# Key parts through DRAM, shared middle and low parts, and value products in groups of four in a pipelined cross-attention kernel

**Profile.** The page is one execution under the profiler, slowest core; times in us unless marked ns, Lnnn a source line. Parts: engine busy times, 40 slices in busy tenths (PEclk is TensorE's granted clock), DMA queues, the critical chain, the costliest instruction groups (busy, mean ns, idle before and its releaser), DMA issues. The chain is left out here.

```text
span 4138.4 us, 119122 instructions
## 1 busy us (share of the span) xinstructions
PE 3703.7 (89%) x45824; PEld 2658.9 (64%) x45824; DVE 3290.0 (79%) x7238; ACT 2310.4 (56%) x5089; POOL 1311.2 (32%) x1898
## 2 busy tenths in 40 slices
PE   4788999999999999999999999999999999999986
PEld 3456666666676666666666667666667666666654
DVE  3588888888888888888888888888888888888763
ACT  0345565555565555566555556555556555556653
POOL 2432333332333332333332233333233333233210
PEclk9999999999999999999999999999999999999997
DMA  2223233333223333323333223333322333332321
GB/s 68 64 65 77 59 80 85 84 86 78 70 67 84 85 85 78 73 63 85 85 86 84 70 64 80 85 84 86 78 70 67 84 85 85 78 73 64 85 73 43
DMA packets 226039, 315.09 MB, mean 76 GB/s; under 512 B 141814, under 2 KB 150888, under 8 KB 225372
## 3 DMA queue, kind: packets, MB, share of 16 engines
q1 hardware_dynamic: 225628, 308.59, 30.6%
HBM read 159.63 MB, written 6.55 MB: 40 GB/s over the span
## 5 line engine op out<-in xcount | busy, mean ns | idle before, releaser
L1841 ACT ACTIVATE prob<-unit 128x400 f32<-128x400 f32 x3072 | 1424.3, 502 | 886.2 <-PE unit L1529 780.6
L2033 DVE TENSOR_REDUCE mx<-rowmax 128x1 f32<-128x481 f32 (+3 forms) x2496 | 1548.6, 648 | 251.7 <-PE rowmax L1498 243.7
L1529 PE MATMUL unit<-q_stack,k_stack 128*128 128x200 bf16 x6144 | 919.4, 259 | 128.2 <-PEq L2360 123.8
L1498 PE MATMUL rowmax<-khi,q_rows 128*128 128x481 bf16 (+3 forms) x2496 | 878.7, 386 | 77.2 <-DVE mx L2033 74.0
L1529 PEld LDWEIGHTS unit<-q_stack,k_stack 128*128 128x128 bf16 x6144 | 541.4, 101 | 459.3 <-issue 240.7
L1540 PE MATMUL pv_acc<-prob,v_aug 128*9 128x100 f32 x24576 | 721.5, 254 | 13.0 <-ACT prob L1841 12.4
L1540 PEld LDWEIGHTS pv_acc<-prob,v_aug 128*9 128x9 f32 x24576 | 490.1, 91 | 265.9 <-issue 158.8
L1498 PEld LDWEIGHTS rowmax<-khi,q_rows 128*128 128x128 bf16 (+1 forms) x2496 | 248.4, 105 | 272.3 <-DVE mx L2033 133.3
L2281 POOL TENSOR_TENSOR kf<-kf,khi 128x481 f32<-128x481 f32 (+1 forms) x192 | 213.3, 1111 | 470.9 <-ACT kf L1809 466.3
L2269 POOL TENSOR_TENSOR stat_cross<-stat_cross,minus_half 100x1 f32<-100x1 f32 x96 | 53.1, 553 | 641.3 <-DVE stat_cross L1969 641.3
L2285 POOL TENSOR_TENSOR klo<-kf,kmid 128x481 bf16<-128x481 f32 (+1 forms) x192 | 212.1, 1105 | 15.4
(11 more groups left out here) (190 smaller groups left out, 6234.5 us busy)
## 6 DMA issues: line engine op xcount, KB each, us to landing
ctxT<-in_ctxT SPq DMA_DIRECT2D x160, 722.0 KB, 5.4
k_stack<-khi SPq DMA_DIRECT2D x1536, 45.1 KB, 2.1
k_stack<-kmid SPq DMA_DIRECT2D x1024, 45.1 KB, 2.1
k_stack<-klo SPq DMA_DIRECT2D x512, 45.1 KB, 2.1
ctxN<-in_ctx_main SPq DMA_DIRECT2D x32, 704.0 KB
q_stack<-q_parts SPq DMA_DIRECT2D x768, 12.5 KB
q_stack<-mrow SPq DMA_DIRECT2D x128, 0.8 KB
x<-in_x SPq DMA_DIRECT2D x32, 50.0 KB
```

The lines of the kernel that those rows point to most:

```text
L1498: mm(rowmax[0:w, n % 2, 0:cw], flat[:, t * P:t * P + w], kpart[L, "hi"][:, at:at + cw], start=True, stop=True).then_inc(sem(f"max{L}_score ...
L1529: last = mm(unit[:, u % 2, i * 2 * T:(i + 1) * 2 * T], k_stack[:, p, at:at + P], qs[:, 2 * p * T:2 * (p + 1) * T], start=True, stop=True)
L1841: nc.scalar.activation(prob[u % PROBS][:], unit[:, u % 2, 0:GROUP * T], ACT.Exp, scale=scale).then_inc(sem(f"prob{L}"), 1)
L2033: v.tensor_reduce(mx[L][0:w, t, s:s + 1], rowmax[0:w, n % 2, 0:K_CUTS[s][1]], AX.X, ALU.max).then_inc(sem(f"max{L}_read"), 1)
```

**Old kernel.**

- median of 3 runs: 4142.92 us (4142.09 to 4147.89)
- profiled execution, its own time: 4142.89 us
- span in the trace: 4138.4 us
- TensorE matmul busy: 3703.7 us, 89%
- VectorE busy: 3290.0 us, 79%
- ScalarE busy: 2310.4 us, 56%
- GpSimd busy: 1311.2 us, 32%
- share of the 16 DMA engines, queue q1: 30.6%, 308.59 MB

**Task.**

```python
# x: (32, 100, 128), ctx: (32, 1444, 128), 16 heads of width 8
q = heads(x @ Wq); k = heads(ctx @ Wk); v = heads(ctx @ Wv)
att = softmax(q @ k.T / sqrt(8))        # 16 x 100 x 1444 per batch, twice
out = merge(att @ v) @ Wo
```

**Patch.** Each layer's three key parts are written to DRAM once (`park_keys`), and the stack is filled from there, both pairs of a group of heads in one transfer (24 transfers a layer instead of 48). The middle and low parts of both layers share one buffer each. The ring of probability buffers grows from six to nine, and value products are issued four units at a time instead of three. The table of places of all iterations is new; of it only parts of the loop's are shown, and the last three places of TensorE's `cross2` are those of `pv2T`, `o2T` and `out2`. In the loop's table the first numbers of a stream are its own ticks, the second the places that they get.

```diff
-PROBS = 6
-PV_UNITS = 3
+KSTACKED = 16 * len(TERMS)
+PROBS = 9
+PV_UNITS = 4
...
     "loop": {
         "tensor": {
             "prep1": (
                 [0.1, 1.2, 45, 47, 49, 52, 54, 56],
-                [0.556, 3.39, 24.257, 26.751, 35.307, 81.8, 101.197, 107.916]),
+                [0.556, 1.679, 14.642, 37.196, 57.582, 85.22, 92.778, 106.926]),
             "pv1": (
-                [3.35, 6.2, 9.05, 11.9, 14.75, 17.6, 20.45, 23.3, 26.15, 29, 31.85, 34.7, 37.55, 40.4, 43.25, 46.1],
+                [4.3, 8.1, 11.9, 15.7, 19.5, 23.3, 27.1, 30.9, 34.7, 38.5, 42.3, 46.1],
...
             "cross2": (
...
-                112.12, 113.453, 114.127]),
+                106.755, 111.175, 116.039, 116.714]),
...
         "vector": {
             "cross2": (
                 [0.4, 115, 116.3, 119.5],
-                [0.625, 110.726, 112.822, 116.338]),
+                [0.625, 109.728, 115.408, 117.215]),
...
             "cross1": (
-                91.578, 94.438, 99.923, 107.47, 109.419, 110.101, 111.81, 112.428, 113.348]),
+                87.599, 90.01, 102.013, 105.847, 106.528, 108.407, 109.499, 111.07]),
...
-        kpart = {(L, n): sb(f"k{n}{L}", [P, S], BF16) for L in (1, 2) for n in ("hi", "mid", "lo")}
+        kpart = {(L, "hi"): sb(f"khi{L}", [P, S], BF16) for L in (1, 2)}
+        for n in ("mid", "lo"):
+            kpart[1, n] = kpart[2, n] = sb(f"k{n}", [P, S], BF16)
...
+        k_dram = {L: nc.dram_tensor(f"k_parts{L}", (3, D, S), BF16).ap() for L in (1, 2)}
...
+                    def park_keys(L):
+                        for n, part in enumerate(("hi", "mid", "lo")):
+                            sp.wait_ge(*nth(f"k{L}_{part}", 3))
+                            sp.dma_start(k_dram[L][n], kpart[L, part][:]).then_inc(sem(f"k{L}_parked"), 16)
+
                     def stack_keys(L, g):
 
                         for t, (kp, _) in enumerate(TERMS):
-                            for p in (2 * g, 2 * g + 1):
-                                sp.dma_start(k_stack[16 * t:16 * t + 16, p, :],
-                                             kpart[L, kp][16 * p:16 * p + 16, :]).then_inc(sem(f"k{L}_stacked{g}"), 16)
+                            part = k_dram[L][("hi", "mid", "lo").index(kp)]
+                            src = part[32 * g:32 * (g + 1)].rearrange("(p r) s -> r p s", r=16)
+                            sp.dma_start(k_stack[16 * t:16 * t + 16, 2 * g:2 * g + 2, :], src).then_inc(sem(f"k{L}_stacked{g}"), 16)
...
                         stack_queries(1)
+                        yield 58
+                        park_keys(1)
                         yield LAST
                         sp.wait_ge(*nth("q1_stacked", STACKED))
+                        sp.wait_ge(*nth("k1_parked", 48))
...
                             yield 77.7 + 11.4 * g
-                            for part in ("hi", "mid", "lo"):
-                                sp.wait_ge(*nth(f"k1_{part}", 3))
+                            sp.wait_ge(*nth("k1_parked", 48))
...
+                    def keys2():
+                        yield 105
+                        park_keys(2)
+                        yield LAST
+                        sp.wait_ge(*nth("k2_parked", 48))
...
                                 other(act, "maxima2", "max2_read", MSTEPS)
-                                for g in range(4):
-                                    other(act, "cross2", f"k2_stacked{g}", STACKED)
                                 other(act, "prep1", "k1_lo", 3)
...
                         pool_eng.wait_ge(*nth(f"k{L}_hi", n + 1))
+                        if L == 2 and n == 0:
+                            other(pool_eng, "prep1", "k1_parked", 48)
```

More of the change, by code:

```diff
@@ L161 @@
             "prep1": (
-                [0.2, 5, 50],
-                [1.2, 1.8, 5.688]),
+                [0.2, 5, 50, 58],
+                [1.2, 1.8, 6.885, 14.085]),
             "stacks1": (
                 [77.7, 89.1, 100.5, 111.9],
-                [22.716, 29.916, 37.717, 44.916]),
+                [27.125, 30.725, 34.325, 37.925]),
             "maxima1": (
                 [19.85, 32, 44.15, 56.3],
-                [37.117, 52.117, 53.092, 60.917]),
+                [41.525, 46.13, 53.092, 60.917]),
         },
@@ L201 @@
                 [1.8, 58.5],
-                [1.19, 2.434]),
+                [1.19, 4.159]),
             "local": (
@@ L233 @@
             "prep1": (
-                [0.2, 5, 50],
-                [1.2, 4.336, 44.775]),
+                [0.2, 5, 50, 58],
+                [1.2, 2.743, 45.278, 52.478]),
             "cross1": (
                 [14, 98],
-                [9.05, 85.901]),
+                [8.626, 86.163]),
+            "maxima1": (
+                [19.85, 32, 44.15, 56.3],
+                [35.469, 55.281, 75.962, 84.963]),
             "stacks1": (
                 [77.7, 89.1, 100.5, 111.9],
[L241 to L244, removed]
+                [58.087, 61.687, 68.762, 72.362]),
+            "keys2": (
+                [105],
+                [65.287]),
         },
@@ L288 @@
                  45.35, 50, 66, 69, 72, 73.8, 75.6, 77.4, 78.2, 79.7, 81.2, 82.7, 87],
[5 rows of a table removed]
[5 rows of a table added]
             "prep1": (
                 [0.6, 46, 48, 50, 53, 55, 57],
[1 row of a table removed]
[1 row of a table added]
             "local": (
                 [2, 29, 31, 34.5, 36.5, 38.5, 40.5, 41, 43, 45, 47, 49, 51, 68],
-                [7.281, 32.146, 34.141, 38.784, 40.681, 42.718, 45.256, 45.816, 47.259, 49.233, 50.503, 52.065,
-                 53.626, 74.763]),
+                [6.857, 33.315, 35.213, 39.473, 41.835, 43.702, 45.787, 46.347, 48.407, 49.677, 50.947, 52.508,
+                 54.07, 75.092]),
             "keys2": (
                 [98.7, 100.7, 102.7],
-                [48.125, 54.536, 58.633]),
+                [30.143, 60.697, 63.975]),
         },
         "vector": {
+            "prep1": (
+                [1.8, 58.5],
+                [2.176, 54.775]),
             "local": (
@@ L318 @@
                  39.65, 41, 42.35, 43.7, 44.375, 45.05, 46.4, 47.75, 49.1, 50.45, 51.8, 56.525],
[4 rows of a table removed]
[4 rows of a table added]
             "cross1": (
                 [50, 52, 54, 56, 57, 59, 60, 62, 64, 67.5, 71, 72.8, 74.6, 76.4, 78.5, 85, 89, 90, 92, 94, 96.5],
[2 rows of a table removed]
[2 rows of a table added]
         },
         "gpsimd": {
+            "prep1": (
+                [6, 47, 49, 51],
+                [2.743, 10.563, 19.821, 26.945]),
             "local": (
                 [3, 5.5, 8, 14, 16, 18, 20, 22, 24, 26, 28, 33.8, 35.8, 37.2, 37.8, 39.2, 39.8, 41.2, 42.5, 60],
[L331 to L335, removed]
+                [5.791, 8.626, 10.013, 14.161, 16.255, 18.413, 22.722, 24.13, 25.537, 29.846, 31.345, 38.35, 40.261,
+                 41.294, 42.579, 43.612, 44.664, 45.697, 47.434, 68.072]),
+            "cross1": (
+                [58, 61, 91],
+                [52.654, 54.88, 82.899]),
             "keys2": (
                 [99.5, 101.5, 103.5],
[L338 to L341, removed]
+                [58.087, 61.894, 65.171]),
         },
@@ L348 @@
                 [0]),
-            "prep1": (
-                [0.2, 5, 50],
-                [1.2, 16.8, 53.27]),
             "stacks2": (
                 [7, 12.5, 24, 30, 35.5, 47],
-                [1.8, 9, 18.939, 26.738, 31.666, 46.07]),
+                [1.2, 8.4, 17.393, 20.993, 29.835, 50.435]),
+            "cross1": (
+                [14, 98],
+                [12, 105.385]),
+            "prep1": (
+                [0.2, 5, 50, 58],
+                [12.6, 13.2, 43.235, 54.035]),
             "maxima2": (
                 [22.55, 36.5, 50.45, 64.4],
[L357 to L360, removed]
+                [16.793, 27.872, 40.628, 57.946]),
             "stacks1": (
                 [77.7, 89.1, 100.5, 111.9],
-                [60.47, 73.83, 85.323, 94.964]),
+                [59.821, 72.665, 87.41, 99.959]),
             "maxima1": (
                 [19.85, 32, 44.15, 56.3],
-                [67.67, 81.03, 92.523, 102.164]),
+                [70.797, 81.176, 94.538, 103.559]),
+            "keys2": (
+                [105],
+                [91.01]),
         },
@@ L490 @@
                  39.65, 41, 42.35, 43.7, 44.375, 45.05, 46.4, 47.75, 49.1, 50.45, 51.8, 56.525],
[8 rows of a table removed]
[4 rows of a table added]
         },
         "gpsimd": {
+            "local": (
[3 rows of a table added]
             "prep1": (
                 [6, 47, 49, 51],
-                [3.044, 11.462, 14.368, 28.965]),
-            "local": (
[3 rows of a table removed]
[1 row of a table added]
             "cross1": (
                 [58, 61, 91],
[1 row of a table removed]
[1 row of a table added]
             "keys2": (
                 [99.5, 101.5, 103.5],
[1 row of a table removed]
[1 row of a table added]
         },
@@ L520 @@
                 [0]),
+            "prep1": (
+                [0.2, 5, 50, 58],
```

(111 more changed lines are left out.)

**Predicted.** The prediction took TensorE to bound the loop's 28 full iterations. Its terms, -28 + 12 - 2, gave about -18 us, shaded to -15: 4128 us, range 4090 to 4162.

**Outcome.** Run time went down by 2.5%.

The kernel after takes 4040.34 us (median of 4 runs, 4036.01 to 4040.51) against 4142.51 us before: a ratio of 0.9746, 95% interval 0.9732 to 0.976. That is 102 us less, and 50 us under the low end of the forecast.

The account below looks back on a forecast made before the run.

Parts of the forecast that it names:

- the price of a group: TensorE's value products in groups of four: 24 instead of 32 entries per batch at 0.11 us each, 28 us less.
- Waits that the prediction put at nothing: TensorE in the loop: only 3.4 us waited for ScalarE's probabilities from 1000 to 2000 us, so hardly any wait removed.
- one drain: The third drain, after the loop: its plan is 2 us shorter.
- The tail: End of each iteration: query rows ahead of the normalising give back about 0.8 us in 28 iterations, 22 us, 12 counted.
- SyncE has slack: Key transfers: parking adds six, those to the stack halve, and SyncE has slack ahead of the scores; no time counted.
- The buffers: Probability buffers in the loop: three more remove hardly any wait on TensorE; no time counted.
- The strongest way to slower: Loop: serial tail counts in full, parked keys delay stack or queries 1 us per iteration; 28 + 22 - 28, 4165 us.

**Why the gain was nearly seven times the one foretold.**

**The main cause.** The prediction was 15 us less, and 102 us less was measured. TensorE bounds the loop before and after (it is busy 92% and 93% of it), and it got faster mainly because the fp32 value products interrupt its other work less often: 678 unbroken runs of them in the program instead of 932, 21 in a turn of the loop instead of 29. Splitting the groups in halves, with the new order, the nine buffers and the keys' way through DRAM all kept, made 960 runs and took 4142.1 us, as much as the kernel before (4142.5), against 4040.3 us for the kernel after; its waits were those of the kernel after.

How much of the 102 us the fewer runs bring is known between two bounds. A run costs 0.21 us in TensorE's own steps, as read in the traces, and 254 fewer of them are 54 us. Splitting the groups cost 0.36 us a run in the whole time, and by that they are 92 us. The higher bound counts what clock and waits did with the number of runs. The kernel with halved groups has 28 runs more than the kernel before and shorter waits, and takes the same time, so the new order may have a cost of its own that hides in this number. The remaining 10 to 48 us are not assigned.

**The step that failed: the price of a group.** The prediction took 0.11 us for a group's entry, from three units of value products at 0.63 us and six at 1.15 us, and counted eight fewer entries a batch as 28 us. The mechanism was right, and the count too (254 fewer runs against 256 entries); the term was sized at a half to a third of the 54 to 92 us. Three things were left out. First, the price that falls on the instruction ahead: it is stretched by 0.09 us, which a pair of groups standing together can't show. With it a run costs 0.21 us. Second, the clock: the stretches at the lower clock fell from 13.9 to 13.1 us a turn with the change and rose to 14.0 us with the groups halved, and a step from score to score takes 0.167 us in them instead of 0.086. Third, waits: idle time fell by 1.0 us a turn with the change and rose by 0.45 us with the halves. In a turn the change removed 1.6 us of work (counted at the full clock, an estimate that halves what is busy at the lower one; eight runs at 0.21 us are 1.7), 0.4 us by the clock and 1.0 us of idle time; the halves brought 2.4, 0.5 and 0.45 us back. Why the halves cost 0.27 us of full-clock work a run and the fewer groups returned 0.20 is not settled.

**Waits that the prediction put at nothing.** It counted next to no change in TensorE's waits ahead of the turn's end. But the wait for the row maxima fell from 61.7 to 17.3 us over 27 turns, 1.6 us a turn, and that is more than the whole 1.0 us of idle time that went. It came with the new order and its buffers and not with the number of runs, as the kernel with halved groups keeps it (17.8 us). What it is worth in time is open: in the kernel before, with one group of value products moved into that wait, 0.6 us of idle time a turn went and the time stayed (4143.2 us), as the clock took it back. The prediction put 2 us on one drain, and the fills and drains together became some 20 us shorter, with 30 of the 254 fewer runs in them.

**Why a run has a price.** The value products have nine columns of weights each and write at four different partition offsets, 32 apart, and every other matmul of the kernel has another layout. The stretch ahead is 0.09 us from bf16 and from fp32 matmuls alike (0.297 against 0.205 us, 0.204 against 0.110), so it isn't the change of type. It isn't narrowness alone either. In the kernel before, ahead of the transposes of three or four columns a score's step stays 0.086 us, while ahead of the row maxima with 64 columns it is 0.179 us, as ahead of the value products. Two score matmuls take 0.27 us there and 0.18 us ahead of a product of 100 columns:

```profile
1105.68 0.34 PE L1529 MATMUL unit<-q_stack,k_stack 128*128 128x200 bf16 x2
1105.95 0.39 PE L1498 MATMUL rowmax<-khi,q_rows 128*64 128x482 bf16 x1
1106.27 0.34 PE L1529 MATMUL unit<-q_stack,k_stack 128*128 128x200 bf16 x2
1106.45 0.51 PE L1687 MATMUL bank_c<-ident,sm 100*100 100x100 f32 x4
```

The Trainium skill, in TensorEngine Tiling (Array Packing), Key Properties, says: "Changing tiling mode (not just tile) drains the TensorE". The trace agrees in kind: 0.09 us ahead of each run and 0.12 us with it. No run here changed the layout of the products alone, so that it is the tiling is argued, not shown.

**The tail, taken for 12 us, cost 8.** The prediction read from the places that the end of the turn would be 0.8 us longer in the new order and counted about half, without a number that says half. It is 0.3 us longer (10.1 against 9.8 us from the last matmul of the value products to the restart): 8 us over 28 turns. The direction was right, and that 12 us came near is luck. The cause was right in part. VectorE's 1.82 us write of the query rows does stand ahead of the normalising, and TensorE waits 2.9 us for it. But a wait of 2.3 us in the same stretch went, and the restart became shorter by 1.4 us:

```profile
1096.06 1.82 DVE L2042 TENSOR_TENSOR q_rows<-qhi,head_mask 128x1600 bf16<-128x1600 bf16 x1
1097.79 0.25 DVE L2094 RECIPROCAL stat_cross<-bank_s 100x16 f32<-100x16 f32 x1
1098.08 0.29 DVE L2095 TENSOR_TENSOR junk_cross<-bank_s,stat_cross 100x128 f32<-100x128 f32 x1
```

**SyncE was rightly left out.** The prediction held that SyncE has slack. The kernel after with its transfers to the stack split in two again, 48 a layer, took 4039.7 us, the time of the kernel after, though queue q1 moves 379.58 MB in it against 308.59 before.

**The buffers were judged too simply.** The prediction held that three more probability buffers remove hardly any wait, since TensorE's matmuls waited only 3.4 us in 1000 us for probabilities. Over 27 turns TensorE's weight loads waited 146 us for probabilities before and 152 us after, so on TensorE that reading stands. But with six buffers the new order deadlocks, so the buffers are a condition of it. With groups of four in the old order, six buffers made ScalarE wait 181 us over 27 turns for a buffer, and nine buffers with the keys' way through DRAM were 23 us faster (4221.8 against 4244.7 us). No run that has a time changed the number of buffers alone, so what they are worth is not shown.

**The strongest way to slower did not occur.** It was 4165 us, from a tail counted in full and 1 us a turn of delay by the parked keys. No wait of TensorE for keys is among its rows after. But the change is slower than before in other mixtures: groups of four with the old order took 4221.8 us with all the new code and 4244.7 us with the old.

**What to carry to other kernels.**

Where TensorE bounds a loop, count how often its layout or kind of work changes, not only how long each kind takes, and price a change by the step ahead of it as well as by the group itself; runs of unequal length give the price of the run itself, and the step ahead of it has to be read beside the same step elsewhere. Change group size, ring size and order together, since a larger group in an order laid for a smaller one cost 79 to 102 us here, about as much as the whole change brought. And before trusting the value of a filled wait, look whether the granted clock moves with it.

**What the runs showed of the hardware that was not expected.**

The granted clock of TensorE falls to its lower level, 1.2 of 2.4 GHz (0.50), around each turn's end, where TensorE is nearly idle, and stays there for some time after the restart. Before (columns: stretch, its length, busy time and count of TensorE's matmuls, its weight loads, VectorE, ScalarE and GpSimd, granted clock, DMA share, GB/s):

```profile
1121.50:1127.40 5.90, 1.37 (x5) 0.65 (x4) 3.68 (x10) 0.25 (x1) 0.00 (x0) 0.50 0.09 18
1127.50:1131.00 3.50, 3.48 (x19) 2.17 (x23) 2.70 (x9) 2.07 (x6) 0.55 (x1) 0.50 0.62 196
1138.00:1141.00 3.00, 3.00 (x34) 2.46 (x34) 1.78 (x4) 0.90 (x2) 0.00 (x0) 0.50 0.01 1
```

From 1127.5 to 1131.0 TensorE is busy throughout and passes 19 instructions, where the same 3.5 us at the full clock hold 54 (last row below), of another mix. So a turn's end costs more than its idle time. It falls again at 1138, behind the 1.72 us wait for the row maximum; in 26 of 27 turns before the clock falls there. The kernel after has a group of value products there, the wait is 0.70 us in this turn and at most 1.0 us in any, and the clock stays up at this place:

```profile
1107.00:1112.00 5.00, 4.09 (x83) 2.65 (x82) 4.86 (x9) 3.85 (x9) 3.32 (x2) 0.99 0.69 196
1112.50:1116.00 3.50, 3.48 (x54) 2.57 (x53) 3.23 (x8) 2.02 (x6) 0.20 (x1) 1.00 0.69 144
```

The saving isn't safe, though. With one group moved into the wait of the kernel before, the clock fell there in only 9 of 27 turns, but in 26 of 27 it fell once more some 110 us into the turn, ahead of the tail, which it did in 1 of 27 before. The time stayed (4143.2 us). In the kernel after it falls once more at some 100 us of the turn, in 19 of 27 turns.

The wait for the row maximum itself comes from VectorE's cast of 128x100 elements, 0.21 us elsewhere, which takes 2.76 us while GpSimd writes `q_rows` for 2.94 us (VectorE and then GpSimd, in the kernel after):

```profile
1108.58 2.76 DVE L2035 CAST qmid<-qr 128x100 bf16<-128x100 f32 x1
```

```profile
1108.33 2.94 POOL L2352 TENSOR_TENSOR q_rows<-qhi,head_mask 128x1600 bf16<-128x1600 bf16 x1 [0.95 <-DVE qhi L2032]
```

The Trainium skill, in SBUF — State Buffer, section SBUF: two separate sides, describes the port pair that VectorE and GpSimd share as a lock for a whole instruction, under which "the other fully blocks". The trace agrees: both end within 0.1 us of each other.
